# Two graph layers on eight cores: the residual of seven slabs computed feature by token and added into the PSUM bank by VectorE, the unit matrix added to the diagonal cells, and the edge squares computed on GpSimd

### What is the reference?

```python
# x: 4096 x 128 f32, adj: 4096 x 4096 f32
def gnn0(input, adj, weight, bias):
    a = adj + eye(n)
    d = rsqrt(sum(a, axis=1))
    return (d[:, None] * a * d[None, :]) @ (input @ weight) + bias

def gnn1(z, dist, W, B):
    sens = exp(-(1.0 / dist - 1.0) ** 2 / (2.0 * 0.5 * 0.5))
    return where(dist < 1.0, sens, 0.0) @ (z @ W + B)

h = maximum(layernorm(x), 0)            # layernorm: no scale, no shift, eps 1e-5
x = x + gnn0(h, adj, weight0, bias0)
h = maximum(layernorm(x), 0)
x = x + gnn1(h, adj, weight1, bias1)
```

### What was edited?

- For seven slabs the residual is made feature by token. `x_turned` is loaded again, the token means are subtracted, the centred bias is added and the square root of the degree is multiplied on, with means and roots read as rows that are broadcast over the 128 partitions from a DRAM scratch tensor (`token_rows`). VectorE adds the result into the slab's bank, ahead of the products of the groups 14 and 15. The four matmuls against the unit matrix remain for the core's own slab alone.
- The token means come from 32 new matmuls of one column in the first phase, and the centred bias from one more. VectorE transposes means and roots in blocks of 32, and ScalarE or SyncE stores them to DRAM.
- The summand `support` of the residual (the unit matrix of the reference) goes, for these slabs, into the cells on the diagonal: GpSimd adds the unit matrix to them after they are summed and before they are multiplied.
- The first square of each pair of edge tiles moves from ScalarE to GpSimd.
- A token buffer takes three slots of the cell store in place of one, and the assignment of cells to slots is made with these slots kept out.

```diff
-XB = 3
+XB, XB_CELLS = 3, 3
...
+XB_END = XB0 + XB * XB_CELLS
+EARLY_ROOTS, EARLY_AT, ROOTS_LATE_AT = 5, 12, 5
...
+ROWS_AT = 2
+XB_BEFORE = [8]
+TURN = 32
...
+        xb = [flat[:, (XB0 + n * XB_CELLS) * CELL:(XB0 + n * XB_CELLS + 1) * CELL] for n in range(XB)]
+        xb_rows = [flat[:, (XB0 + n * XB_CELLS + 1) * CELL:(XB0 + (n + 1) * XB_CELLS) * CELL].rearrange("p (r i) -> p r i", r=2)
+                   for n in range(XB)]
+        centred_bias = means[:, TILES:TILES + 1]
...
+        def rows_read(n):
+            return P // TURN * 16 * (2 if ORDER[n] < EARLY_ROOTS else 3)
...
+        def rows_of(j):
+            return token_rows_d[:, j * SLAB:(j + 1) * SLAB].rearrange("(o r) i -> o r i", o=1).to_broadcast([P, 2, SLAB])
+        def store_rows(eng, row, turned, first, end):
+            tiles = slice(first * SLAB_T, end * SLAB_T)
+            for a in range(P // TURN):
+                eng.dma_start(token_rows_d[row].rearrange("(t a i) -> a t i", t=TILES, a=P // TURN)[a, tiles],
+                              turned[a * TURN + tiles.start:a * TURN + tiles.stop, :]).then_inc(rows_out, 16)
         @block.sync
         def _(sp):
+            def load_tokens(n):
+                j = ORDER[n]
+                sp.wait_ge(residual_ready, n - XB + 1)
+                if j == OTHER:
+                    sp.dma_start(xb[n % XB], x_d).then_inc(xb_in[n % XB], 32)
+                    return
+                sp.dma_start(xb[n % XB], xt_d[j]).then_inc(xb_in[n % XB], 16)
+                sp.wait_ge(rows_out, rows_read(n))
+                sp.dma_start(xb_rows[n % XB], rows_of(j)).then_inc(xb_in[n % XB], 16)
...
+                if len(loads) - turn in XB_BEFORE:
+                    load_tokens(XB + XB_BEFORE.index(len(loads) - turn))
...
+                    sp.wait_ge(means_summed, 1)
...
-            for j in range(XB, SLABS):
-                sp.wait_ge(slab_done, j - XB + 1)
-                sp.dma_start(xb[j % XB], x_d[ORDER[j]].rearrange("p (t f) -> p t f", f=D)).then_inc(xb_in[j % XB], 16)
+            for n in range(XB + len(XB_BEFORE), SLABS):
+                if n == ROOTS_LATE_AT:
+                    sp.wait_ge(roots_ready, 4)
+                    store_rows(sp, 1, roots_turned, EARLY_ROOTS, OTHER)
+                load_tokens(n)
...
+            def mean0(j):
+                for t in range(SLAB_T):
+                    k = j * SLAB_T + t
+                    last = pe.matmul(bank[DEG_BANK][:, TILES + k:TILES + k + 1], xt[j][:, tile_cols(t)], share[:, :],
+                                     start=True, stop=True)
+                return last
...
+                last = mean0(j)
+            last.then_inc(means_summed, 1)
+            pe.wait_ge(bias_in, 16)
+            pe.matmul(bank[DEG_BANK][:, 2 * TILES:2 * TILES + 1], centre[:, :], bias_turned, start=True, stop=True)\
+              .then_inc(means_summed, 1)
...
+                    if r == g:
+                        pe.wait_ge(eyed, STEP_T * (g + 1))
...
             def finish(n):
                 j = ORDER[n]
                 if j < OTHER:
+                    pe.wait_ge(residual_ready, n + 1)
                     for g in range(STEPS, PAIRS):
                         cell_products(g, (2 * j, 2 * j + 1))
-                else:
-                    pe.wait_ge(own_out, own_groups)
-                    pe.wait_ge(dlog_ready, STEPS + 1)
-                    pe.matmul(bank[j][:, :], ident[:, :], own_acc[:, :], start=True, stop=False, skip_group_check=True)
+                    return
+                pe.wait_ge(own_out, own_groups)
+                pe.wait_ge(dlog_ready, STEPS + 1)
+                pe.matmul(bank[j][:, :], ident[:, :], own_acc[:, :], start=True, stop=False, skip_group_check=True)
                 pe.wait_ge(residual_ready, n + 1)
                 for t in range(SLAB_T):
-                    rest = xb[n % XB][:, t, :] if j < OTHER else residual_own[:, t, 1:D + 1]
-                    last = pe.matmul(bank[j][:, tile_cols(t)], rest, ident[:, :], start=False, stop=True,
+                    last = pe.matmul(bank[j][:, tile_cols(t)], residual_own[:, t, 1:D + 1], ident[:, :], start=False, stop=True,
                                      skip_group_check=True)
-                last.then_inc(slab_done, 1)
+                last.then_inc(own_done, 1)
...
             def invert_edges(q):
                 t = recip[q % RECIPS]
-                act.wait_ge(masked, q + 1)
-                if q >= RECIPS:
-                    act.wait_ge(divided, q - RECIPS + 1)
-                act.activation(t, edge_tiles(q), ACT.Square).then_inc(edge_squared, 1)
-                act.activation(edge_tiles(q), edge_tiles(q), ACT.Square, scale=-1.0, bias=1.0).then_inc(off_one, 1)
                 act.wait_ge(edge_squared, q + 1)
                 act.activation(t, t, ACT.Ln, bias=tiny[:, :]).then_inc(edge_log, 1)
+                act.activation(edge_tiles(q), edge_tiles(q), ACT.Square, scale=-1.0, bias=1.0).then_inc(off_one, 1)
                 act.wait_ge(edge_log, q + 1)
                 act.activation(t, t, ACT.Exp, scale=-1.0).then_inc(inverted, 1)
...
             def norm_parts(n):
                 j = ORDER[n]
-                act.wait_ge(slab_done, n + 1)
                 if j == OTHER:
                     act.wait_ge(centred1, 1)
+                else:
+                    act.wait_ge(multiplied, products_through(j, len(work)))
...
+                if s == ROWS_AT:
+                    act.wait_ge(means_ready, 1)
+                    store_rows(act, 0, means_turned, 0, SLABS)
+                if s == EARLY_AT:
+                    act.wait_ge(roots_ready, 2)
+                    store_rows(act, 1, roots_turned, 0, EARLY_ROOTS)
                 if s == STEPS - 1:
-                    wait_slots(act, range(XB0, XB0 + XB))
-                    for j in range(XB):
-                        act.dma_start(xb[j], x_d[ORDER[j]].rearrange("p (t f) -> p t f", f=D)).then_inc(xb_in[j], 16)
-                if s == EDGES_FROM + 1:
-                    wait_slots(act, range(EDGE0, XB0))
+                    wait_slots(act, range(XB0, XB_END))
+                    act.wait_ge(rows_out, rows_read(0))
+                    for n in range(XB):
+                        act.dma_start(xb[n], xt_d[ORDER[n]]).then_inc(xb_in[n], 16)
+                        act.dma_start(xb_rows[n], rows_of(ORDER[n])).then_inc(xb_in[n], 16)
...
+            def add_unit(s):
+                slot = slot_of[s, s]
+                pool.wait_ge(summed, number[load_of[s, s]] + 1)
+                for a in range(STEP_T):
+                    square_at = store[:, slot, a, a * P:(a + 1) * P]
+                    pool.tensor_tensor(square_at, square_at, ident[:, :], ALU.add).then_inc(eyed, 1)
+            def square_edges(time):
+                for q in edges_of(time, 1):
+                    pool.wait_ge(masked, q + 1)
+                    if q >= RECIPS:
+                        pool.wait_ge(divided, q - RECIPS + 1)
+                    pool.tensor_tensor(recip[q % RECIPS], edge_tiles(q), edge_tiles(q), ALU.mult).then_inc(edge_squared, 1)
+            for s in range(STEPS + 1):
+                if s < STEPS:
+                    add_unit(s)
+                if s == EDGES_FROM + 1:
+                    wait_slots(pool, range(EDGE0, XB0))
+                square_edges(s)
+            for n in range(SLABS + 2):
+                square_edges(STEPS + 1 + n)
...
-            def add_bias(n):
-                if n == 0:
-                    dve.wait_ge(consts_in, 3 * 16)
-                dve.wait_ge(xb_in[n % XB], 16 * (n // XB + 1))
-                tokens = xb[n % XB]
+            turned = [0]
+            def residual(n):
+                j, tokens, rows_in = ORDER[n], xb[n % XB], xb_rows[n % XB]
+                dve.wait_ge(xb_in[n % XB], 2 * 16 * (n // XB + 1))
+                if j == OTHER:
+                    own_residual(tokens.rearrange("p (t f) -> p t f", f=D))
+                    return
+                turned[0] += 1
+                dve.tensor_tensor(tokens, tokens, rows_in[:, 0], ALU.subtract).then_inc(less_mean, 1)
+                dve.wait_ge(less_mean, turned[0])
+                dve.scalar_tensor_tensor(tokens, tokens, centred_bias, rows_in[:, 1], ALU.add, ALU.mult).then_inc(residual_turned, 1)
+                dve.wait_ge(residual_turned, turned[0])
+                dve.wait_ge(multiplied, products_through(j, stepped_work))
+                dve.tensor_tensor(bank[j][:, :], bank[j][:, :], tokens, ALU.add).then_inc(residual_ready, 1)
+            def own_residual(tokens):
+                dve.wait_ge(consts_in, 3 * 16)
                 dve.tensor_tensor(tokens, tokens, bias[0][:, :].unsqueeze(1).to_broadcast([P, SLAB_T, D]), ALU.add).then_inc(biased, 1)
-            def residual(n):
-                j, tokens = ORDER[n], xb[n % XB]
-                if n:
-                    add_bias(n)
-                dve.wait_ge(biased, n + 1)
+                dve.wait_ge(biased, 1)
```

(79 more changed lines are left out.)

### What does the profiler show before the change?

The page is one execution under the profiler, slowest core; times in us unless marked ns, Lnnn a source line. Parts: engine busy times, 40 slices in busy tenths (PEclk is TensorE's granted clock), DMA queues, the critical chain, the costliest instruction groups (busy, mean ns, idle before and its releaser), DMA issues.

```text
span 350.9 us, 4728 instructions; the slowest of 8 cores (344.7 to 350.9 us)
## 1 busy us (share of the span) xinstructions
PE 317.4 (90%) x1156; PEld 192.0 (55%) x1156; DVE 247.8 (71%) x419; ACT 147.9 (42%) x352; POOL 2.8 (1%) x20
## 2 busy tenths in 40 slices
PE   4994783893989999998998999999999999999997
PEld 2883442372445755544573856664664566766664
DVE  0289957968687878827886798848952979984441
ACT  2441230030303123020307845566699498789600
POOL 3000000000000000000000000000000000000000
PEclk9996599698899999999999999999999999999999
DMA  7999999999999998995979857499992110100000
GB/s 184 324 332 348 329 325 343 338 337 342 332 340 340 321 343 296 279 298 180 286 262 290 219 200 243 150 306 320 338 329 86 32 62 30 32 1 2 0 0 30
DMA packets 19385, 80.25 MB, mean 229 GB/s; under 512 B 2080, under 2 KB 2848, under 8 KB 13344
## 3 DMA queue, kind: packets, MB, share of 16 engines
q1 hardware_dynamic: 18352, 78.91, 68.8%
q10 hardware_dynamic: 1008, 1.05, 1.5%
HBM read 79.69 MB, written 0.26 MB: 228 GB/s over the span
## 4 chain that ended last, share of the span: by engine, by line
PE 50%; DMA 29%; SPq 14%; DVE 5%; issue 2%; DVEq 0%
DMA store<-adj_cells 26%; PE bank L555 18%; SPq L469 12%; PE bank L560 9%; PE bank L641 7%; PE bank L574 6%; DVE row_part L870 4%; DMA store<-adj_own 3%; PE bank L631 2%; PE bank L608 2%; PE bank L622 2%; SPq L447 1%; PE bank L652 1%; PE bank L537 1%; DVE row_part L891 0%
## 5 line engine op out<-in xcount | busy, mean ns | idle before, releaser
L555 PE MATMUL bank<-store,support 128*128 128x512 f32 x308 | 144.9, 614 | 6.9 <-DMA store<-adj_cells 6.9
L555 PEld LDWEIGHTS bank<-store,support 128*128 128x128 f32 x308 | 59.4, 197 | 70.5 <-issue 69.5
L870 DVE TENSOR_TENSOR row_part<-row_part,store 128x1024 f32<-128x1024 f32 x46 | 56.4, 1226 | 22.7 <-DMA store<-adj_cells 19.6
L560 PE MATMUL bank<-store,support 128*128 128x256 f32 x280 | 66.9, 388 | 3.9 <-ACT support L725 3.9
L560 PEld LDWEIGHTS bank<-store,support 128*128 128x128 f32 x280 | 53.8, 194 | 20.4 <-issue 14.1
L702 ACT ACTIVATE degree<-bank 128x2 f32<-128x2 f32 (+1 forms) x15 | 2.6, 171 | 143.5 <-PE bank L537 143.5
L574 PE MATMUL bank<-store,support 128*128 128x512 f32 x64 | 28.7, 595 | 1.9 <-DMA store<-adj_own 1.9
L641 PE MATMUL bank<-store 128*128 128x512 f32 x56 | 25.0, 592 | 0.0
L932 DVE TENSOR_TENSOR store<-store 128x1024 f32<-128x1024 f32 x16 | 19.4, 1222 | 7.8 <-ACT store L741 7.7
L919 DVE TENSOR_TENSOR store<-store 128x1024 f32<-128x1024 f32 (+3 forms) x26 | 21.7, 836 | 2.7
L916 DVE TENSOR_TENSOR store<-store 128x1024 f32<-128x1024 f32 (+3 forms) x26 | 21.6, 830 | 2.5 <-DMA store<-adj_cells 2.5
(11 more groups left out here) (100 smaller groups left out, 294.8 us busy)
## 6 DMA issues: line engine op xcount, KB each, us to landing
store<-adj_cells SPq DMA_DIRECT2D x39, 1024.0 KB, 22.6
store<-adj_cells SPq DMA_DIRECT2D x22, 512.0 KB, 10.8
store<-adj_own SPq DMA_DIRECT2D x8, 1024.0 KB, 8.7
store<-adj_cells SPq DMA_DIRECT2D x31, 256.0 KB, 10.8
store<-adj_cells SPq DMA_DIRECT2D x8, 768.0 KB, 17.2
store<-x_turned SPq DMA_DIRECT2D x8, 256.0 KB, 6.0
store<-x_tiles SPq DMA_DIRECT2D x5, 256.0 KB, 2.6
store<-x_tiles ACTq DMA_DIRECT2D x3, 256.0 KB, 8.5
```

What stands on the lines that cost most here:

```text
L555: last = pe.matmul(bank[j][:, :].rearrange("p (h w) -> p h w", w=W), support[:, k, 0:D], cut, start=first, stop=False, skip_group_check=True)
L560: last = pe.matmul(bank[j][:, half], support[:, k, 0:D], store[:, slot, a, :], start=first and n == 0, stop=False, skip_group_check=True)
L870: add = dve.tensor_tensor(pair, pair, c[:, at:at + 2], ALU.add)
```

### How long did it take before?

| | us |
|---|---|
| median of the two timed runs | 352.18 (351.75 and 352.6) |
| the profiled execution's own time | 352.42 |
| span of its slowest core, the one that the profile shows | 350.9 |
| spans of the eight cores | 344.7 to 350.9 |
| PE busy | 317.4 (90%) |
| DVE busy | 247.8 (71%) |
| ACT busy | 147.9 (42%) |
| POOL busy | 2.8 (1%) |
| DMA | 80.25 MB, mean 229 GB/s |

### What did the forecast say?

TensorE was taken to set the end from 187.74 us, and transfers the pace before. The sum was 352.2 - 6.2 (removed matmuls) + 0.5 (new waits) = 346.5 us, 8 times in 10 between 343.8 and 352.0.

### What happened to the run time?

The changed kernel takes 375.62 us (median of 11 runs, 367.53 to 377.32) where the kernel before takes 351.44 us (10 runs). The kernel is 5% slower.

What follows compares the result with a forecast made beforehand.

Steps and rivals of the forecast that it cites:

- strongest case to the other side: Transfer-bound part: fewer slots and a later first-phase end hold back loads; 7 us plus 1.5 us reach the end, 354.5 us.
- the eight slabs cost 7.6 us, absorbed: First phase: 32 one-column matmuls at 0.95 us per four cost 7.6 us, absorbed by TensorE's idle 12.3 us in 45 to 100 us.
- GpSimd's adds and squares should stay off the path: GpSimd's unit-matrix additions and edge squares were expected to add nothing to the path; no time was allowed for them.
- mostly late, where the DMA share is 0.12: Scratch rows and wider token buffers: some 4 MB more transfers, mostly late when DMA is little used; no time added.
- The gain: Path on TensorE: removing four unit-matrix matmuls a slab, 0.89 us each slab, for seven slabs saves 6.2 us.
- the allowance for new waits: Residual needed in the bank ahead of a slab's last products: 0.5 us allowed for new waits.

### Why was the prediction wrong?

The prediction said 346.5 us (343.8 to 352.0), from 6.2 us taken off TensorE's last stage and 0.5 us of new waits. Measured was a ratio of 1.0498, 5% slower (the median of all runs is 375.62 us). Even its strongest case to the other side, 354.5 us, was far short of that. Two causes of about equal size and a smaller third make the loss: each put alone into the kernel before, the mean matmuls in the first phase, GpSimd's work and the new assignment of slots cost 2.9%, 2.8% and 1.6%.

**The first phase: the step that failed is "the eight slabs cost 7.6 us, absorbed".** The price of four one-column matmuls was taken from a row at TensorE's upper level, 0.95 us, without asking whether the level would stay. In five of eight cores of the profiled execution it was not reached in that phase: the loop's 128x512 matmul took 1.06 to 1.2 us to the end in place of 0.59 us, the four mean matmuls took 1.71 us, and the first product came at 66.3 us and not at 41.5 us. The absorption itself was right: in cores at the upper level the mean matmuls alone cost nothing (347.0 to 351.4 us). With these matmuls alone put into the kernel before, four cores stayed at 1.2 GHz and ended at 360.1 to 362.5 us, and the ratio was 1.029; with 24 more matmuls ahead of the loop all cores went through it at 2.4 GHz, and the changed kernel fell from 1.0498 to 1.0273. The Trainium skill, page "TensorE: Matmul & The Clock Gate", Part 1, says that the slow clock is the default and activity releases it; the trace agrees in the cores that rose, whose loop starts with matmuls of up to 1.19 us and goes on with 0.59 us. In the five others it does not: TensorE was busy almost without a gap from 4 to 60 us, and the matmuls stayed at 1.06 to 1.2 us.

**GpSimd: the step that failed is "GpSimd's adds and squares should stay off the path".** No engine waited long for a GpSimd instruction, but VectorE instructions that ran beside one were drawn out. A VectorE sum of 0.43 us that met a square took 1.86 us, a residual instruction of 0.75 us took 2.2 us, one of four columns 1.34 us in place of 0.16 us. Those sums stand ahead of the degrees, so TensorE waited, and after a wait of 2.5 us it ran at the lower level for a while (granted 0.57 in 200 to 208 us, 6.75 us for work of 3.62 us). With GpSimd's part alone put into the kernel before, VectorE was busy 267.9 us in place of 247.8 us with the same instructions, and the ratio was 1.0284. With it taken out of a kernel that had the warming matmuls ahead of the loop, the old slots and no rows to read, the ratio fell from 1.018 to 0.9943. The Trainium skill, "GPSIMD Engine Reference", 8. Key points, says that GpSimd shares its SBUF interfaces with VectorE and contends with instructions that have two SBUF inputs. The trace agrees: the instruction that makes the messages, with one input in PSUM, kept its duration (343 ns, 344 before), and four of them that ran beside a square took 1.12 us together.

**The slots and the rows: the step that failed is "mostly late, where the DMA share is 0.12".** The slots were named as part of the strongest way to the other side, but mis-sized and left out of the sum; the transfer of the rows was put at nothing. Six slots fewer put cells that are used later under one of the core's own pieces. The piece's load stood on SyncE's queue and waited 21.3 us for their products, with all later loads behind it; the last own pieces were issued at 241.6 us and not at 225.5 us. The assignment alone, put into the kernel before, gave a ratio of 1.0155. In the changed kernel the burst that followed met the loads of the broadcast rows: a transfer of rows is 16.9 us of core 2's chain, in a stretch where the DMA share is 0.94 and had been 0.12. With the warming matmuls all cores had a quick first phase, and still the four that waited 13.5 to 27.9 us for a late transfer of rows or cells ended at 359.3 to 361.9 us, and the three that did not at 349.5 to 351.2 us. Giving the slots back and reading no rows, in one step, took 1.0273 to 1.018. How much of that is the rows' was not measured.

**The gain: the mechanism was right, its size was not.** The 28 matmuls were gone, priced at 6.2 us. With all three losses taken out (and the rows and the unit matrix left out of the computation), the last stage, from its first products to the end of the span, took 76.7 us (273.5 to 350.2) where it had taken 79.1 us (271.8 to 350.9): 2.4 us less and not 5.7. TensorE was busy 71.2 us of it in place of 76.5 us, so 5.3 us of the saving are there, and idle 5.5 us in place of 2.6 us: it waited 0.8 and 1.5 us for a residual that now has to be in the bank first, and 0.4 us for ScalarE. The term that was mis-sized is the allowance for new waits, 0.5 us. The two traces come from different chips, and on one chip the whole kernel was some 2 us faster than the kernel before (ratio 0.9943).

The three alone multiply to 1.075 and do not add up in the changed kernel; that one delay hides behind another there is a reading and was not tested. The runs were on several chips, so the steps from 1.0498 to 0.9943 hold only within their intervals. The unit additions and the squares were not measured apart except for one pair of kernels whose intervals overlap (1.0327 and 1.024).

### What carries over to other kernels?

Before pricing small matmuls in a starting phase by a row, ask at which clock level that row was taken and whether the phase will still reach it with the new mix; read the level from durations. An idle engine is not free: a GpSimd instruction on SBUF must be priced by what it does to the VectorE instructions beside it, and above all to those ahead of a wait of TensorE. When a buffer takes slots from a pool that a program assigns, look for the first load in the queue whose slot now comes free later, as everything behind it moves too.

### What did the runs show of the hardware?

- The granted clock of the records was wrong where it mattered: 1.00 in 0 to 45 us in the five cores whose matmuls took nearly twice their time there (1.06 us and not 0.59). Where a record does show the lower level, durations agree with it: at a granted 0.57 work of 3.62 us took 6.75 us. The mean clock of these cores, 0.977 to 0.986, was above that of the quick ones, 0.956 to 0.970. The Trainium skill, "TensorE: Matmul & The Clock Gate", Seeing it yourself, warns that the clock events of a trace can be unreliable and should be checked against the cost; the trace agrees.
- One and the same loop ran at either level, by core and by execution: a core that had risen stayed up with the mean matmuls in the loop, one that had not did not rise for 55 us. Twelve microseconds of nothing but one-column matmuls and their weight loads, TensorE busy all the time, ran at a granted 0.50.
- With late loads one core of each neighbouring pair fell behind, by 7 to 9 us with the assignment of slots alone. With the mean matmuls behind the loop, in 260 to 270 us, core 0 moved 164 GB/s at a DMA share of 0.90 and core 1 moved 270 GB/s at 0.98. With the slots alone the late core of a pair did not move less in 250 to 270 us (283 to 339 GB/s against 280 to 331 GB/s), but its last own pieces were issued later (242.6 to 246.9 us against 241.0 to 242.1 us). Why one of the two falls behind was not tested.
